# The attention output product on two 64-row tiles, and the feed-forward products issued in groups of two up and two down

## What was changed

In the attention product, `w_out` has one chunk's 64 state rows in partitions 0 to 63 and the next chunk's in 64 to 127, and `sr` has the gated state twice, in two diagonal blocks, with zeros beside them. Before, one product on all 128 rows gave both chunks with 256 columns; now two products on 64 rows each take only the block that isn't zero, 128 columns each, into two PSUM banks. VectorE's addition reads them in the new order. In the feed-forward, `mid` gets four slots, and the order up, down, up, down becomes up, up, down, down, with the ups one pair ahead. At the tile's end the attention product of the next tile's group 0 stands ahead of the last two down products.

```diff
@@ -73,7 +73,7 @@
         w_proj = sb("w_proj", [P, CH, 4 * STATE + 3])
         w_out = sb("w_out", [P, CH // 2, P])
         z = sb("z", [P, 2, GC, T])
-        mid = sb("mid", [P, 2, 2, HC * T])
+        mid = sb("mid", [P, 4, 2, HC * T])
         vec = sb("vec", [P, 4, CH])
         tap = sb("tap", [P, 4, CH])
         head0 = sb("head0", [P, CH, 2])
@@ -347,9 +347,9 @@
                             for u in range(4 * (s - 2), 4 * (s - 1)):
                                 act.wait_ge(up_done, it * NU + (u + 1))
 
-                                if u >= 2:
-                                    act.wait_ge(down_done, it * NU + (u - 1))
-                                nc.scalar.activation(mid[:, u % 2], pf[:, u % 2], ACT.Gelu_apprx_tanh,
+                                if u >= 4:
+                                    act.wait_ge(down_done, it * NU + (u - 3))
+                                nc.scalar.activation(mid[:, u % 4], pf[:, u % 2], ACT.Gelu_apprx_tanh,
                                                      bias=cols[:, 1 + u % 2:2 + u % 2]).then_inc(mid_done, 1)
                                 if u % 2 == 0 and s < NG:
                                     affine(lambda i: z[:, s % 2, i, :], it, 2, s, vec[:, G4], vec[:, B4],
@@ -560,7 +560,8 @@
                             if GC * s % QC == 0:
                                 dve.wait_ge(xt_loaded[GC * s // QC], (it + 1) * 16)
                             dve.wait_ge(attn_done, layer * (TILES * NG + 1) + n * NG + (s + 1))
-                            v.tensor_tensor(xg, xg, attn_ps.rearrange("p a (c t) -> p (a c) t", t=T),
+                            pairs = xg.rearrange("p (c a) t -> p a c t", a=2)
+                            v.tensor_tensor(pairs, pairs, attn_ps.rearrange("p a (c t) -> p a c t", t=T),
                                             ALU.add).then_inc(x1_done, 1)
                             dve.wait_ge(x1_done, it * NG + (s + 1))
                             if s >= 2:
@@ -727,8 +728,10 @@
                 def attn(s):
 
                     for i in range(GC // 2):
-                        last = mm(attn_ps[:, i // 2, (i % 2) * 2 * T:(i % 2 + 1) * 2 * T],
-                                  w_out[:, GC * s // 2 + i, :], sr[:, :], start=True, stop=True)
+                        for par in range(2):
+                            own = slice(STATE * par, STATE * (par + 1))
+                            last = mm(attn_ps[:, par, i * T:(i + 1) * T], w_out[own, GC * s // 2 + i, :],
+                                      sr[own, par * T:(par + 1) * T], start=True, stop=True)
                     last.then_inc(attn_done, 1)
 
                 attn(0)
@@ -805,23 +808,29 @@
                                       xt[own, HC * j:HC * (j + 1), 1:T + 1], start=True, stop=True)
                         last.then_inc(up_done, 1)
 
-                    up(0)
-                    for u in range(NU):
-                        if u + 1 < NU:
-                            up(u + 1)
+                    def down(u):
                         j, k = u // 2, u % 2
-                        if u == NU - 1:
-                            pe.wait_ge(mid_done, it * NU + u)
-                            attn(0)
                         pe.wait_ge(mid_done, it * NU + (u + 1))
                         if k == 0 and j >= 2:
                             pe.wait_ge(x4_done, it * NH + (j - 1))
                         for par in range(2):
-                            last = mm(py[HID * par:HID * (par + 1), j % 2, :], w_down[:, k, :], mid[:, u % 2, par, :],
+                            last = mm(py[HID * par:HID * (par + 1), j % 2, :], w_down[:, k, :], mid[:, u % 4, par, :],
                                       start=k == 0, stop=k == 1)
                         last.then_inc(down_done, 1)
-                        if u % 4 == 3 and u // 4 in B_GROUPS:
-                            b_next[B_GROUPS.index(u // 4)]()
+
+                    up(0)
+                    up(1)
+                    for j in range(NH):
+                        if j + 1 < NH:
+                            up(2 * j + 2)
+                            up(2 * j + 3)
+                        else:
+                            pe.wait_ge(mid_done, it * NU + (NU - 1))
+                            attn(0)
+                        down(2 * j)
+                        down(2 * j + 1)
+                        if j % 2 == 1 and j // 2 in B_GROUPS:
+                            b_next[B_GROUPS.index(j // 2)]()
                 tile_loop(pe, tile)
 
 
```

## What the kernel has to compute

```python
xn = layernorm(x.reshape(b, t, d), ln_attn_g, ln_attn_b)
k, v, r = xn @ Wk, xn @ Wv, sigmoid(xn @ Wr)
states = scan(s = decay * s + k * v)          # over time
x = x + (r * states @ Wo).reshape(b, t, f, h) # the attention output product
xn = layernorm(x)
x = x + gelu(conv3_over_frequency(xn) + freq_b)
xn = layernorm(x)
x = x + layernorm(depthwise_conv3_over_time(xn) + time_b)
mid = gelu(x @ ffn_W1 + ffn_b1)               # 64 -> 256
x = x + (mid @ ffn_W2 + ffn_b2)               # 256 -> 64
```

## Where the time went without the edit

| | |
|---|---|
| median of 3 runs | 6771.7 us |
| the profiled execution, its own time | 6769.99 us |
| its span | 6768.2 us |
| PE (TensorE matmul) busy | 6049.3 us, 89% |
| DVE (VectorE) busy | 4529.3 us, 67% |
| ACT (ScalarE) busy | 4479.1 us, 66% |
| up products, L804 | x4096 instructions, 1168.0 us busy |
| down products, L820 | x4096 instructions, 1105.3 us busy; 44.7 us idle before them |
| feed-forward gelu, L352 | x1024, 1130.0 us busy; 446.4 us idle before, 444.9 of it until an up product ended |
| addition of the attention product, L563 | x256, 312.3 us busy; 477.9 us idle before, 475.4 of it until the attention product ended |
| mean granted clock of PE | 0.95 |

### Its profile

One profiled execution on the slowest core, in us unless ns is written; L12 is line 12 of the kernel. 1 busy time (PEld: TensorE's weight loads), 2 busy tenths in 40 slices (PEclk: granted clock), 3 DMA queues, 4 the chain that ended last, 5 costly groups with the idle time before them and its releaser, 6 DMA issues. The chain is left out here.

```text
span 6768.2 us, 128617 instructions
## 1 busy us (share of the span) xinstructions
PE 6049.3 (89%) x47852; PEld 3293.7 (49%) x47852; DVE 4529.3 (67%) x7863; ACT 4479.1 (66%) x10040; POOL 74.4 (1%) x151
## 2 busy tenths in 40 slices
PE   8888899888899988998888988898888998889998
PEld 5445544445444555444464555444454444454444
DVE  3777666676667676667647676667676666766676
ACT  2776666776667676667727676667766667766676
POOL 0000000000000000000000000000000000000000
PEclk9999999999999999999999999999999999999999
DMA  3221222211222212222232212222211222112221
GB/s 130 76 59 49 60 66 69 76 51 51 64 69 69 69 49 58 58 69 76 82 92 70 68 46 63 57 69 75 61 49 56 69 69 76 51 51 63 69 69 38
DMA packets 306983, 442.20 MB, mean 65 GB/s; under 512 B 8352, under 2 KB 271008, under 8 KB 271264
## 3 DMA queue, kind: packets, MB, share of 16 engines
q1 hardware_dynamic: 306336, 433.62, 22.1%
HBM read 299.38 MB, written 134.22 MB: 64 GB/s over the span
## 5 line engine op out<-in xcount | busy, mean ns | idle before, releaser
L352 ACT ACTIVATE mid<-pf,cols 128x1024 f32<-128x1024 f32 x1024 | 1130.0, 1107 | 446.4 <-PE pf L804 444.9
L298 ACT ACTIVATE to<-z,vec 128x128 f32<-128x128 f32 x2048 | 816.8, 482 | 826.4 <-DVE z L541 826.4
L298 ACT ACTIVATE to<-z,tap 128x128 f32<-128x128 f32 x2048 | 986.8, 482 | 278.6 <-DVE z L541 278.6
L804 PE MATMUL pf<-xt,w_up 64*128 64x512 f32 x4096 | 1168.0, 638 | 0.0
L820 PE MATMUL py<-mid,w_down 128*64 128x512 f32 x4096 | 1105.3, 618 | 44.7 <-ACT mid L352 44.7
L298 ACT ACTIVATE z<-z,vec 128x128 f32<-128x128 f32 x2048 | 836.1, 482 | 370.8 <-DVE z L541 366.4
L678 PE MATMUL pa<-xa,w_proj 128*128 128x128 f32 x4352 | 972.1, 308 | 12.8 <-issue 7.0
L679 PE MATMUL pa<-xa,w_proj 128*128 128x128 f32 x4352 | 916.5, 295 | 0.0
L663 PE MATMUL pg<-to 128*64 128x65 f32 x4096 | 375.1, 260 | 479.1 <-DVE to L599 478.0
L678 PEld LDWEIGHTS pa<-xa,w_proj 128*128 128x128 f32 x4352 | 742.3, 212 | 75.5 <-issue 37.7
L679 PEld LDWEIGHTS pa<-xa,w_proj 128*128 128x128 f32 x4352 | 735.7, 212 | 0.0
(11 more groups left out here) (118 smaller groups left out, 8263.1 us busy)
## 6 DMA issues: line engine op xcount, KB each, us to landing
xa<-x_dram SPq DMA_DIRECT2D x68, 1024.0 KB, 6.3
xa<-x_mid_dram SPq DMA_DIRECT2D x68, 1024.0 KB, 6.2
xt<-x_dram SPq DMA_DIRECT2D x64, 1024.0 KB, 6.2
x_mid_dram<-xt SPq DMA_DIRECT2D x64, 1024.0 KB, 5.1
xt<-x_mid_dram SPq DMA_DIRECT2D x64, 1024.0 KB, 6.2
out_dram<-xt SPq DMA_DIRECT2D x64, 1024.0 KB, 5.1
w_proj<-w_proj_dram SPq DMA_DIRECT2D x8, 2072.0 KB, 14.3
w_out<-w_out_dram SPq DMA_DIRECT2D x2, 2048.0 KB, 11.7
```

The costliest lines, as they stand in the source:

```text
L298: last = nc.scalar.activation(dst(i), z[:, s % 2, i, :], ACT.Identity, bias=bias[:, c:c + 1], scale=scale[:, c:c + 1])
L352: nc.scalar.activation(mid[:, u % 2], pf[:, u % 2], ACT.Gelu_apprx_tanh, bias=cols[:, 1 + u % 2:2 + u % 2]).then_inc(mid_done, 1)
L804: last = mm(pf[:, u % 2, par, :], w_up[own, k * P:(k + 1) * P], xt[own, HC * j:HC * (j + 1), 1:T + 1], start=True, stop=True)
```

## A guess before measuring

The prediction took both stages as bound at or near TensorE. It summed 130 us from feed-forward grouping and 130 us from the smaller attention product to 260 us less, 6510 us, range 6430 to 6620.

## On the chip

New time over old: 0.9748, so faster.

The changed kernel took 6602.74 us (median of 4 runs, 6594.04 to 6608.88) against 6773.14 us for the kernel before: a ratio of 0.9748, 95% interval 0.9731 to 0.9765. That is 170 us less, where the prediction had 260 us less. The profiled execution took 6600.35 us, its span is 6598.5 us.

What follows compares the result with a forecast made beforehand.

Steps and rivals of the forecast that it cites:

- Two ups and two downs take 3.8 us in place of 4.14: Feed-forward on TensorE: grouping halves the changes between ups and downs, about 0.2 us each, so a pair takes 3.8 us.
- ScalarE couples in and keeps the pairs of ups and downs at 3.9 us: Feed-forward: with four affine steps between gelus, two pairs take about 7.8 us, or 3.9 us each.
- 4 us a tile, 130 us over all, from the grouping: Feed-forward: 12 pairs save 0.2 us each and the last 4, without affine steps, 0.35; 130 us over 32 tiles.
- The attention product falls from 2.00 to 1.0 us: Attention product: half the columns and two row tiles that can run at once bring 2.00 us to 1.0.
- The product is on a chain over two steps, so every second one counts: First stage: the attention product's 9.7 us chain to its group's convolution spans two steps, so a step gains 0.5 us.
- The two parts add up: Whole kernel: 130 us from the feed-forward and 130 us from the attention product give 260 us together.
- The grouping could hold ScalarE up and cost more than it saves: Feed-forward rival: second ups wait for gelus behind affine steps, 0.5 us a pair beyond savings; 6900 us, slower given 0.04.
- the attention term: Attention product: about 4 us a tile with group 0, 130 us over 32 tiles.

## Looking back

### Why the prediction came out as it did: two mechanisms at work, each term too large, and a clock that fell

The main cause of the 170 us is on TensorE. In the feed-forward it is the number of changes between up products (two tiles of 64 rows) and down products (two tiles of 64 columns). Alternating, an up takes 1.06 us and a down 1.01; two of a kind in a row take 1.92 and 1.87, so each change costs 0.15 to 0.2 us. A pair of runs shows it, both with four buffers for the gelu's output, the ups ahead, and the attention product as before: in groups of two the kernel took 6678 us, alternating 6767, against 6770 before. That the shape of the tiles is what costs, and not another difference between ups and downs, is supported by a third kind of product: the same two projection instructions on the whole array take 0.22 us to the next start behind the old attention product, on the whole array too, and 0.33 behind the new one, on row tiles. In the attention part it is the product's length on a chain: with the small attention tiles alone it took 6666 us.

The Trainium skill, TensorEngine Tiling (Array Packing), Key Properties, says that changing the tiling mode, and not just the tile, drains the engine. The trace agrees that a change costs time, and puts 0.15 to 0.2 us on it; no run tells draining from refilling.

Step by step:

- *Two ups and two downs take 3.8 us in place of 4.14.* Right: 3.79.
- *ScalarE couples in and keeps the pairs of ups and downs at 3.9 us while it also does the affine steps (the scale and bias of the layer norm).* Right: they start 3.79 and 4.01 us apart in turn.
- *4 us a tile, 130 us over all, from the grouping.* Too large. The grouping alone gave 3.0 us a tile (71.4 to 68.4) and 92 us. The term left out is the start of the feed-forward. With the ups a pair ahead, the first downs stand behind the fourth up, which waits for the second gelu, which stands behind four affine steps: TensorE waits 1.00 and then 1.41 us, where it had waited 1.00 and 0.40. The sum had 16 pairs in their steady state and no first one. In the run with the grouping alone, the second down of the third pair starts 1.3 us later after the tile's first up than before, and from there to the tile's end 4.3 us are gained.
- *The attention product falls from 2.00 to 1.0 us.* Too large: to 1.16. What is halved is the streaming of columns: instructions of 256 columns start 0.216 us apart before, and pairs of 128 columns, one on each row tile, 0.11 apart after, eight of either. The change of tile shape at its ends is not halved, so 0.84 us are gained.
- *The product is on a chain over two steps, so every second one counts.* Right: from the product to the convolution released by its group are 8.89 us where it was 9.71. The first stage, which has seven of these products, fell by 2.5 us, or three times 0.82, and group 0's gives 0.84 more: 3.3 us a tile and 104 us for this part alone, not 130.
- *The two parts add up.* Wrong by some 26 us, and the forecast had no term for it: alone they gave 104 and 92 us, together 170. Where the clock stays up they do add up: a feed-forward takes 71.43 us before, 70.60 with the attention tiles, 68.40 with the grouping, and 67.57 with both. In the whole change the granted clock fell to its lower level behind TensorE's waits, in 13 of 32 feed-forwards (1.65 us each, 21 us) and in 8 first stages (1.64 us each, 13 us). With the grouping alone it fell in 4 feed-forwards and with the attention tiles alone in none. In the profiled executions the parts take 18 us from each other, 14 in the feed-forwards and 4 in the first stages, and these are the tiles with a fall; what the medians have beyond the 18 isn't placed. When the first pair of the feed-forward was split so that the 1.41 us wait shrank to 0.40, it fell in no feed-forward, and the kernel took 6561 us.
- *The grouping could hold ScalarE up and cost more than it saves.* It didn't: ScalarE's wait for ups fell from 445 to 319 us. The 6900 us given for this case is 16 waits of 0.5 us in 32 tiles, 256 us, less the grouping's 130; with the waits beyond what is saved, as the prediction put it, it would be 7026.

Together: 260 us were forecast; 26 are missing since the attention term was 104 and not 130, some 38 since the grouping gave 92, and some 26 in what the parts take from each other. All three miss to the same side, and the time, 6603 us, lies inside the range of 6430 to 6620 only near its slow end.

Why the clock fell in just these tiles stays open. The waits of 1.00 and 1.41 us stand in all 32 feed-forwards of the changed kernel, where it fell in 13, and also in all 32 with the grouping alone, where it fell in 4, so the waits alone don't decide it. The 13 come in part as neighbours (five in a row, and twice three). Longer first stages are 2 before and with the grouping alone, 5 with the attention tiles alone, 8 in the whole change and 5 with the first pair split; no run was made to remove them.

### What to carry to other kernels

Where TensorE alternates between products on row tiles and on column tiles, count the changes and price them from the trace, as the start-to-start time of one alternating product less that of the second of two in a row; group products of one kind as far as buffers allow. Deeper buffers and earlier products alone gave 3 us here, which is within the noise, and with the grouping 92. Halving the columns of a short product took it from 2.00 to 1.16 us here and not to 1.0, and as it lay on a chain over two steps of a pipeline, about every second one counted. A regrouping that saves time in the steady state can open a wait at the start (0.40 to 1.41 us here), and the clock can fall behind it (in 13 of 32 tiles here), so look at the first pair and at the granted clock behind each new wait.

### What the runs showed of the hardware

- Two products on row tiles of 64 by 128 with 128 columns each, into two PSUM banks, ran together: the sixteen instructions of the attention product took 1.16 us, where eight instructions with 256 columns on the whole array had taken 2.00.
- A fall of the granted clock to 1.2 GHz behind waits of 1.00 and 1.41 us cost 1.65 us, and it came in 13 of 32 tiles with the same instructions.
- A change of tile shape on TensorE cost 0.15 to 0.2 us between products on two row tiles and on two column tiles, and it showed too where products on the whole array followed row tiles: their first two instructions took 0.33 us to the next start in place of 0.22.
